# Where the set-up of an attention and mixture-of-experts kernel stands in its stage order

**Profile.** How to read it: one execution, slowest core, us unless ns; L and a number is a source line. 1 busy time by engine, 2 the same in 40 slices (tenths; PEclk the granted TensorE clock), 3 DMA queues, 4 the chain that set the end, 5 groups by cost and what they waited for, 6 DMA issues and landing times.

```text
span 899.8 us, 21793 instructions
## 1 busy us (share of the span) xinstructions
PE 819.6 (91%) x7037; PEld 552.8 (61%) x7037; DVE 640.1 (71%) x1768; ACT 652.6 (73%) x1184; POOL 533.0 (59%) x631
## 2 busy tenths in 40 slices
PE   0779999998989989999987889999999999999997
PEld 0335555554545545555555667787888888778664
DVE  4355768866768677875756786877777777777677
ACT  1357888887867858677679878987888887889420
POOL 6246555788796857858647772365666565665000
PEclk9889999999989989999989899999999999999999
DMA  5133343442442312222001145566677688851875
GB/s 163 60 110 101 95 129 105 136 126 84 141 134 65 87 42 78 68 63 70 29 13 39 62 158 194 216 232 245 251 245 254 233 294 270 281 198 50 230 209 171
DMA packets 101382, 128.84 MB, mean 143 GB/s; under 512 B 21143, under 2 KB 81367, under 8 KB 95255
## 3 DMA queue, kind: packets, MB, share of 16 engines
q1 hardware_dynamic: 92183, 108.04, 37.4%
q0 software_dynamic: 9088, 19.42, 6.2%
HBM read 78.79 MB, written 40.56 MB: 133 GB/s over the span
## 4 chain that ended last, share of the span: by engine, by line
PE 55%; POOL 20%; issue 11%; ACT 6%; DVE 5%; DMA 2%; SPq 0%; POOLq 0%; ACTq 0%; DVEq 0%
PE bank L1250 7%; POOL xs_scratch L1118 7%; POOL y_scratch L1125 7%; PE bank L1236 5%; ACT prob L708 4%; PE bank L1267 3%; PE bank L1343 3%; PE bank L1342 3%; PE bank L1341 3%; PE bank L1255 3%; PE bank L1330 3%; PE bank L1332 3%; PE bank L1331 3%; POOL prob L1103 2%; PE bank L1229 2%
## 5 line engine op out<-in xcount | busy, mean ns | idle before, releaser
L708 ACT ACTIVATE prob<-bank,padb,sc 120x512 f32<-120x512 f32 x256 | 178.3, 777 | 77.7 <-PE bank L1255 77.7
L1125 POOL DMA_INDIRECT y_scratch<-yo,ti x156 | 158.0, 1013 | 122.6 <-DVE yo L1038 86.6
L1103 POOL TENSOR_SCALAR_AFFINE_SELECT prob<-prob 120x512 f32<-120x512 f32 x256 | 158.6, 634 | 89.7 <-ACT prob L708 85.6
L814 DVE TENSOR_REDUCE nm<-bank 128x4 f32<-128x480 f32 x256 | 150.4, 649 | 80.6 <-PE bank L1236 80.1
L1017 DVE TENSOR_TENSOR gl<-gf,gh 128x512 fp32r<-128x512 f32 x220 | 150.2, 688 | 49.6 <-ACT gh L754 48.9
L1118 POOL DMA_INDIRECT xs_scratch<-x2r,idx x128 | 127.2, 994 | 34.8 <-issue 34.4
L754 ACT ACTIVATE gh<-gf 128x512 fp32r<-128x512 f32 x220 | 138.5, 630 | 5.1
L1250 PE MATMUL bank<-qblk,kT 32*120 32x512 f32 x512 | 111.7, 646 | 3.4 <-DVE nm L814 3.4
L749 ACT ACTIVATE gf<-bank,wt 128x512 f32<-128x512 f32 x156 | 105.9, 679 | 5.3 <-DVE gl L1017 5.1
L1267 PE MATMUL bank<-prob,vm 120*32 120x128 f32 x2048 | 72.8, 285 | 8.9 <-POOL prob L1103 8.8
L1236 PE MATMUL bank<-kblk,qT 32*128 32x480 f32 x512 | 74.0, 646 | 1.5 <-DMA kblk<-kT 1.5
(11 more groups left out here) (190 smaller groups left out, 1654.8 us busy)
## 6 DMA issues: line engine op xcount, KB each, us to landing
wt<-w_scratch SPq DMA_DIRECT2D x39, 1032.0 KB, 5.1
xt<-xs_scratch SPq DMA_DIRECT2D x39, 280.0 KB, 5.0
w_scratch<-x2t SPq DMA_DIRECT2D x8, 1024.0 KB, 5.1
xs_scratch<-padc SPq DMA_DIRECT2D x15, 280.0 KB, 3.0
x<-in_x SPq DMA_DIRECT2D x16, 256.0 KB, 2.9
qblk<-qT SPq DMA_DIRECT2D x64, 64.0 KB, 2.1
x_scratch<-x SPq DMA_DIRECT2D x16, 256.0 KB, 2.9
fx<-x_scratch SPq DMA_DIRECT2D x16, 256.0 KB, 5.4
```

Source lines behind the costliest of these rows:

```text
L708: e.activation(prob[u % NP][0:LK, :], banks[bi][0:LK, :], ACT.Exp, scale=sc[0:LK, 0:1], bias=padb[0:LK, t:t + 1]).then_inc(a_ex, 1)
L814: e.tensor_reduce(nm[:, g, i // 2, :], bk[:, 0:480].rearrange("p (j k) -> p j k", j=4), AX.X, ALU.max, negate=True).then_inc(v_mx, 1)
L1103: e.affine_select(out=pv, in_=pv, compare_op=ALU.is_ge, fill=0.0, base=0, pattern=[[0, 4], [1, 128]], channel_multiplier=-1).then_inc(p_cu ...
L1125: e.indirect_dma_start(y_dram, bass.IndirectOffsetOnAxis(ap=ti_[r % NWS][:, c:c + 1], axis=0), yo_[r % NYO][:, c, :], None).then_inc(d_y[r ...
```

**Starting point.**

| | us |
|---|---|
| median of 3 runs | 904.52 (900.25 to 906.15) |
| the profiled execution | 901.51 |
| its span in the trace | 899.8 |
| TensorE busy | 819.6 (91%) |
| ScalarE / VectorE / GpSimd busy | 652.6 / 640.1 / 533.0 |
| TensorE busy in 0 to 20 us, 20 to 40, 40 to 60, 60 to 120 | 0.88, 12.94, 15.21, 56.69 |

**Task.**

```
x: (64, 128, 128)   ctx_1024: (64, 120, 128)   mask: (64, 120)   16 heads of 8

Q = layernorm(x) @ wq.T + bq;  K = ctx @ wk.T + bk;  V = ctx @ wv.T + bv
scores = Q K^T / sqrt(8), -inf above the diagonal and where mask is set
x = x + softmax(scores) V @ wo.T + bo

y = layernorm(x);  s = sigmoid(y @ gate_w + bias);  top 2 of 8 experts, weights s / (sum + 1e-6)
out = 0.1 * (shared_expert(y) + sum over the two of w * expert(y))     # gelu, 128 -> 512 -> 128
x = x + out / (max |out| + 1e-6)
```

**Modification.** The set-up is divided into stages that have times in the list, and the loads are reordered:

```diff
+    for slot, stage in ((-9, "km"), (-7.1, "zeros"), (-6.4, "masks"), (-4.5, "ids"), (-3.1, "vis"), (-3.0, "bo")):
+        at(slot, stage, 0)
     for n in range(NG):
         o = 4 * n
...
-        at(o - 5 + .20, "xT", n)
-        at(o - 5 + .21, "xTs", n)
-        at(o - 4 + .20, "q", n)
-        at(o - 3 + .20, "k", n)
+        s = o + 1 if n == 1 else o
+        at(s - 5 + .20, "xT", n)
+        at(s - 5 + .21, "xTs", n)
+        at(s - 4 + .20, "q", n)
+        at(s - 3 + .20 if n else -5.7, "k", n)
...
-        at(o - 6 + .45, "xb", n)
+        at(o - 6 + .45 if n else -1.6, "xb", n)
...
             load_x(0)
+            e.dma_start(km8[:, :], mask).then_inc(d_km8, 16)
             e.dma_start(con[:, :], consts).then_inc(d_con, 16)
             load_ctx(0)
+            for dst, src in ((wk[:, :], wkT), (bqk[:, 1:2], bkT), (wq[:, :], wqT), (bqk[:, 0:1], bqT)):
+                e.dma_start(dst, src).then_inc(d_qk, 16)
             e.dma_start(prob[0][:, :], causal).then_inc(d_cau, 16)
             e.dma_start(prob[1][:, 0:32], unit).then_inc(d_cau, 16)
+            e.wait_ge(v_km, 1)
+            e.dma_start(m_dram, km[:, :]).then_inc(d_km, 16)
             load_x(1)
             load_ctx(1)
+            e.dma_start(visi[0:LK, :], maskT).then_inc(d_vis, 16)
+            for dst, src in ((wv[:, :], wvT), (wo[:, :], woT), (gw[:, :], gate_w), (gb[:, :], gbias.partition_broadcast(128)),
+                             (bv[:, :], bvT), (bob[:, :], bo.partition_broadcast(128))):
+                e.dma_start(dst, src).then_inc(d_small, 16)
             e.wait_ge(d_km, 16)
-            e.wait_ge(v_id, 4)
+            e.wait_ge(v_msk, 2)
             load_m(0)
+            def set_up():
+                load_m(1)
...
+                e.dma_start(w_dram[:, W_UPB:WW], wtail).then_inc(d_wtl, 16)
+
+                e.wait_ge(v_set, 1)
+                for r in range(NE - 1):
+                    e.dma_start(xs_dram[NE * REGION + T * r:NE * REGION + T * r + T].rearrange("(p c) w -> p c w", c=4),
...
+                    if n == 0:
+                        set_up()
```

More of the change, by code:

```diff
@@ L270, in pool @@
         return scores if tiles or stage in ("A", "B") else others
-    for stage, n, i in [("vis", 0, 0), ("bo", 0, 0)] + order:
+    for stage, n, i in order:
         if stage == "up" and not tiles:
@@ L641, in _ @@
             e.wait_ge(d_con, 16)
-            e.wait_ge(d_small, 160)
+            e.activation(identb[:, :], ident, ACT.Copy).then_inc(a_id, 1)
             for stage, n, i in order:
@@ L664, in _ @@
                     bk = banks[bank_of["k", n, 0][0][0]]
+                    if n == 0:
+                        e.wait_ge(d_qk, 64)
                     e.wait_ge(m_K, n + 1)
@@ L1087, in _ @@
                     e.tensor_tensor(row[:, W_DNL:W_DNL + FF], stg_[1], f(row[:, W_DNH:W_DNH + FF]), ALU.subtract).then_inc(p_wl, 1)
+                elif stage == "zeros":
+                    e.memset(kblk_[1][:, :, :, :], 0.0).then_inc(p_kb, 1)
+                    for q in range(2):
+                        e.memset(qblk_[q][:, :, :, :], 0.0).then_inc(p_qb, 1)
+                        e.memset(vm_[q][:, :, :, :], 0.0).then_inc(p_vz, 1)
+                        e.wait_ge(p_vz, 2 * q + 1)
+                        e.memset(vm_[q][:, :, :, :].rearrange("p b g (j s) -> p (b g j) s", s=32)[:, :, 8:9], 1.0).then_inc(p_vz, 1)
+                    for q in range(NRB):
+                        e.memset(x2r_[q][:, :, R_W:RW], 0.0).then_inc(p_set, 1)
                 elif stage == "rs1":
@@ L1182, in take @@
                 return banks[b]
-            bk = take("vis", 0, 0)
-            e.wait_ge(v_vis, 1)
-            e.wait_ge(v_id, 1)
-            e.wait_ge(p_set, 1)
-            e.matmul(bk[:, 0:64], trilb[0:LK, :], vis[0:LK, :], start=True, stop=True)
-            e.matmul(bk[:, 64:128], onesb[0:LK, :], vis[0:LK, :], start=True, stop=True, skip_group_check=True).then_inc(m_vis, 1)
-            bk = take("bo", 0, 0)
-            e.wait_ge(d_small, 160)
-            e.matmul(bk[:, 0:128], bv[:, 0:1].to_broadcast([128, 128]), wo[:, :], start=True, stop=True).then_inc(m_bo, 1)
             e.wait_ge(d_con, 16)
@@ L1197, in _ @@
                 k = 4 * n + i
-                if stage == "xT":
+                if stage == "vis":
+                    bk = take(stage, n, i)
+                    e.wait_ge(v_vis, 1)
+                    e.wait_ge(v_id, 1)
+                    e.wait_ge(p_set, 1)
+                    e.matmul(bk[:, 0:64], trilb[0:LK, :], vis[0:LK, :], start=True, stop=True)
+                    e.matmul(bk[:, 64:128], onesb[0:LK, :], vis[0:LK, :], start=True, stop=True, skip_group_check=True).then_inc(m_vis, 1)
+                elif stage == "bo":
+                    bk = take(stage, n, i)
+                    e.wait_ge(d_small, 96)
+                    e.matmul(bk[:, 0:128], bv[:, 0:1].to_broadcast([128, 128]), wo[:, :], start=True, stop=True).then_inc(m_bo, 1)
+                elif stage == "xT":
                     bk = take(stage, n, i)
```

115 lines of the change are left out of this document (50 added, 65 removed).

**Predicted.** TensorE and what feeds it bound the kernel; the set-up was read through its chain of waits. 14.3 − 1.0 − 0.7 = 12.6 us earlier at the fifth `A` took the profiled 901.51 to 888.9, forecast 892 against the median; range 886 to 900.

**Outcome.** Faster: a run takes 1.1% less time than it did.

The kernel after takes **891.13 us** (median of 6 runs, 889.62 to 894.65), the kernel before in the same series 902.09 (6 runs, 895.59 to 906.15): ratio 0.9888 [0.9858, 0.9917], a gain of 7.5 to 12.8 us. The forecast was 892. A second series of the kernel after, unchanged, gave 891.4 (10 runs), 0.9889 [0.9864, 0.9915].

A forecast was written before the change was run, and what follows sets the result against it.

The forecast's parts named there:

- That the set-up's queues set the end, through the fifth `A`: Set-up: an earlier fifth score product (`A`, first of group 1), forecast at 35.6 us, moves the end.
- Statistics at once: Start of VectorE's list: statistics start at 4.1, `nb` ends at 6.9 (19.00 before); ScalarE's 1.28 us table load is hidden.
- Masks under zeros: Set-up: VectorE's mask casts wait under GpSimd's fills until about 11.7; first `A` at 18.2, 14.3 us earlier.
- The rule on the shared port: VectorE beside GpSimd: whichever starts first keeps the port pair for its instruction; casts would wait for one fill, not three.
- Rival (b): Set-up: VectorE waits for one fill only; first `A` at 15.9, 891 us; chance 0.60 together with the forecast.
- rival (a): Set-up: VectorE is kept out until all zeros are done; first `A` at 21.7, 895.3 us; chance 0.16.
- Moved products: Between first and fifth `A`: moving `q`(1) costs 1.0 us and `k`(1) 0.7 us.
- Second group behind the zeros: Group 1 statistics behind all fills: `nb` at 19.4, before the first `max`; hidden, with 0.8 us to spare.
- Bulk moved back: SyncE's queue: bulk between `qb`(0) and `kb`(1) adds some 7 us; cost zero, 3 us of cover.
- rival (e): SyncE's queue: `kb`(1) is late behind the bulk, by 3 us: 895 us; chance 0.08.
- Rival (c): Between first and fifth `A`: TensorE's slow pace takes at most 4 us; gain 8.6, 896 us; chance 0.10.
- "A shift there should reach the end whole.": Behind the fifth `A`: no later piece waits for an absolute time, so its 12.6 us reach the end.

The follow-up runs named there:

- e1: The kernel after with GpSimd's zero fills put ahead of the statistics again; 893.59 us, ratio to before 0.9909.
- e2: The kernel after with the loads issued in the old order of the kernel before; 897.18 us, ratio to before 0.994.
- e3: The kernel after with `set_up()` called ahead of the stage list, so bulk stands before the first `kblk` DMAs; 899.96 us, ratio to before 0.9976.
- e4: The kernel after with `xT`, `q` and `k` of group 1 in their old slots; 894.28 us, ratio to before 0.9915.
- e6: The kernel after with GpSimd's five zero fills in a row, no semaphore wait between them; 892.13 us, ratio to before 0.9896.
- e10: The kernel after with two idle products in TensorE's wait before the fifth `A`; 892.55 us, ratio to before 0.9894.
- e8: e7 with `vis` moved behind the second `A` and `set_up()` behind `qb`(1); 891.86 us, ratio to before 0.9864.
- e9: e8 with two idle products in TensorE's wait before the fifth `A`; 890.94 us, ratio to before 0.9867.
- e5: The kernel after with the five casts of constants moved from VectorE to ScalarE; 889.87 us, ratio to before 0.9862.
- e7: The kernel after with casts on ScalarE, six loads behind `kb`(0), most zeros behind `rstd`(1), `vis` and `bo` behind the first `A`; 891.78 us, ratio 0.989.
- before again: The kernel before traced once more, unchanged; fifth product at 48.39 us, last output within 0.28 us of its first trace.

**Why the prediction was right.**

- **That the set-up's queues set the end, through the fifth `A`.** Right: foreseen at 35.6, measured at 35.4, and e1 to e4 move it and the time together.
- **The forecast of 892** is closer to 891.13 than its terms are. It set a gain of 12.6 us against a median of 904.52; measured were a gain of 11.0 and, over 6 runs, 902.09. The gain was 1.6 us too large and the base 2.4 too high, and the two nearly cancel: that part is luck.
- **Statistics at once.** Right: foreseen at 6.9, measured at 6.8; `km` and `con` landed in time, and the table load is gone from the chain (it went at 0.81).
- **Masks under zeros.** The mechanism was right and the first cast was through at 11.97, where 11.7 was forecast for the end of `vm0` (measured 11.78). The term mis-sized was what followed: "Both `mrow` casts (0.70) end at 12.4". The second ended at 14.16 and `causb` at 16.18, since each waited for one more fill. I had taken the meeting for one that ends once VectorE is let in; the rows show that it starts anew with the casts behind it. `load_m`(0) was issued at 14.25 for 12.4, and `vis` passed at 18.11, in place of about 17.1. The first `A` came at 19.60, 1.4 later than forecast.
- **The rule on the shared port** ("SBUF — State Buffer", section "Who interferes with whom", of the Trainium skill) says that the second to come waits until the first is done. In the kernel after that fits the casts behind the first (2.2 and 2.1 us, one fill each) and not the first (three fills); nor does it fit e6 (all five) or the second cast in e10 (two). Rival (b) did not come; rival (a) came in e6, whose first product at 21.55 is close to the 21.7 it gave.
- **Moved products.** 1.0 and 0.7 us were to be lost between the first and the fifth `A`. Measured from first to fifth: 15.8 us after against 15.5 before in the same view (48.01 less 32.55), so 0.3 in place of 1.7; in the second pair of traces it is 16.0 against 15.8. From the second to the third product it took 4.08 us against 3.62 before, so `q`(1) cost 0.5 and not 1.0; from the third to the fourth 3.08 against 3.09, so `k`(1), at 0.97 us, cost nothing and not 0.7. The two errors, +1.4 and −1.4, cancel: the 12.6 us is right partly by luck.
- **Second group behind the zeros.** Right: `nb` of group 1 ended at 20.35, before the first product did (21.53), and TensorE waited 0.65 us for its `xhat` at 22.18 without loss against the spacing before.
- **Bulk moved back.** Right that it cost nothing, wrong in the cover. Pad writes were to end at about 27 and the weights at 28, 3 us before the keys. They ended at 29.16 and 31.35: the bulk began at 21.43, its pad writes took 4.81 us in place of 4.18 and the two weight loads 2.15. With the keys ready at 31.35 no cover was left in the first trace, and in the second the bulk was 0.15 us late and TensorE waited 0.21. Where the bulk was later still the fifth `A` waited for it, 1.12 us in e1 and 0.45 in e10: this is rival (e), held off by a margin of nothing. Ahead of the loop the bulk cost most of the gain (e3).
- **Rival (c), a slow pace that takes part of the shift.** Not between the first and the fifth `A`, where I had put it. Right behind it (42 to 48 us) there was such a stretch in the first trace and none in the second, whose first `x` came 2.0 us earlier. Against the kernel before it took only 0.3 us (a shift of 12.3 at the first `x` for 12.6), for that trace has low stretches there too, 0.53 from 48 to 51 us and 0.67 from 54 to 57.
- **"A shift there should reach the end whole."** In the second trace, of the shortest run of its ten, it did (13.7 at the end), in the first it lost 2.3 us, most of it in front of the first routed tile. In the medians it gave 11.0 and 10.7 us. The first interval, to 12.8, just takes in 12.6, the second, to 12.3, does not. By the medians e1 to e4 lost 1 to 2 us as well, but e6 none (a fifth `A` 9.8 us earlier, 9.9 us gained) and e10 0.4. Whether there is a steady loss, and what would make it, is not shown. The sentence is wrong for what comes earlier still: e8 and e9 brought the fifth `A` forward by 2.6 and 2.4 us more and won nothing that can be measured (0.9864 and 0.9867 against 0.9888). In their traces part of that goes before the first `x`, where e8's granted clock is low, and part at a longer wait some 320 us later, which may belong to the moved casts and not to the start.

**What to carry to other kernels.**

Order the loads and the constants by who needs them first, and read the chain of waits of the first microseconds for it: the order of the small loads was worth 6 us here, and keeping the bulk out from in front of the keys 8.8 us. When bulk moves back, work out again when the next urgent transfer behind it is due: the 3 us of cover were gone here. Count a small VectorE cast, copy or product under a row of GpSimd instructions at whole instructions of GpSimd's, for each of them anew, or give it to ScalarE. When a start is moved forward, look again at the same meeting of engines further on; a gain in the start can be only as good as the order in which VectorE and GpSimd meet later.

**What the runs showed of the hardware.**

- A VectorE cast that waits on GpSimd's fills can be passed over by more than one: 3 fills (4.0 us) in the kernel after, 2 fills (3.96 us) for the second cast in e10, all five (7.3 us) in e6. In the rest of the kernel the same happens to products of 64 elements per row beside GpSimd's `x<-x,bob` and `affine_select`: 1.55, 3.41 or 4.00 us for `oh<-eq,pm` near 300 us, 1.82 or 4.30 to 4.36 for `eq<-eq,con` near 360. In the two traces of the kernel before, `oh<-eq,pm` took 3.41 and 1.55 us: part of what makes traces of one kernel differ.
- Not every VectorE instruction waits. In e5 the statistics of group 1 ran at 9.60 under the `qblk0` fill in 0.87 us, as long as in the clear (0.86), and the aggregation behind them at 10.50, under `vm0`, in 0.38; the `tensor_scalar` of 128x4 behind these stood from 10.92 for 1.00 us, until the `vm0` fill was over.
- Two `mrow` casts on ScalarE took 1.08 us under the fills in e5, and 1.08 us in e7, where GpSimd was idle at that time (8.53 to 11.45): the fills did not hold ScalarE up.
- TensorE's granted clock fell to 0.50 at 31.8 us in e8, inside its wait of 2.4 us in front of the fifth `A`, and not there in e9, where 1.5 us of the wait were filled, nor in the kernel after, where it was unfilled. Two traces of one kernel differ in this: the kernel after had a low stretch from 41.0 to 47.8 us in the first and none before 194 in the second.
- At the start the clock row says less than it seems to. It reads 1.00 in the first 27 us of the kernel after, while the products run at half pace (1.93 and 2.02 us at 19.60 and 23.67, 1.03 at 27.75). But the trace holds no clock record before 27.3 us, and a window without one reads 1.00. In the other traces the first record lies between 22.96 (e1) and 38.95 us (before again), and the products turn fast there: in e1 the second takes 1.07 us at 24.91, in before again the second still 1.93 at 36.84 and the third 1.09 at 40.82. In the start the duration of a known product tells the pace. A window of the kernel after:

```profile
21.00:24.00 3.00, 2.35 (x28) 1.00 0.21 53
```
